# A decoder layer with attention and routed experts: expert choice and gates moved on VectorE, second norm's statistics one slot earlier

## What was changed

`choose` (pick, chosen, base: the one-hot of the two best experts) moves on VectorE from slot k = 1 to k = 9, behind `shares`. The multiplication that makes `gate` moves from GpSimd into `choose`, between pick and chosen; `choose` so waits for `shared`, and TensorE's count waits for the third step of `chose` instead of the second. `second_norm` (the residual sum `y2`, its statistics and their aggregation) moves on VectorE from k = 15 to k = 13, so it comes ahead of the last duo's maxima of the half-step, behind `positions`.

```diff
@@ TensorE, count(b)
-                pe.wait_ge(chose.sem, chose.count(b, 2))
+                pe.wait_ge(chose.sem, chose.count(b, 3))
@@ VectorE, choose(b)
+                dve.wait_ge(shared.sem, shared.count(b))
                 if slotted.due(b - 1):
                     dve.wait_ge(slotted.sem, slotted.count(b - 1))
                     dve.wait_ge(count_mm.sem, count_mm.count(b - 1))
...
                 nc.vector.tensor_tensor(pick[:, :, :, :].rearrange("p c t e -> p t c e"),
                                         expert[:, :].unsqueeze(1).unsqueeze(1).to_broadcast([P, T2, TOP, E]),
                                         which[:, :, 0:TOP].unsqueeze(3).to_broadcast([P, T2, TOP, E]), ALU.is_equal)\
+                  .then_inc(chose.sem, 1)
+                nc.vector.tensor_tensor(gate[:, :, :], grown[:, :, 0:TOP].rearrange("p t c -> p c t"),
+                                        share[:, :].unsqueeze(1).to_broadcast([P, TOP, T2]), ALU.mult)\
                   .then_inc(chose.sem, 1)
@@ VectorE, emit
                     if is_of(CROSS, r) and k == 1:
                         routing_logits(r[1])
-                        choose(r[1])
...
                     if is_of(CROSS, r) and k == 9:
                         shares(r[1])
+                        choose(r[1])
...
-                    if is_of(CROSS, p) and k == 15:
+                    if is_of(CROSS, p) and k == 13:
                         second_norm(p[1])
                     if s is not None and not early(s) and k == 15:
                         values(*s)
@@ GpSimd
-            def gates_of_chosen(b):
-
-                pool.wait_ge(shared.sem, shared.count(b))
-                pool.wait_ge(chose.sem, chose.count(b, 3))
-                ready()
-                nc.gpsimd.tensor_tensor(gate[:, :, :], grown[:, :, 0:TOP].rearrange("p t c -> p c t"),
-                                        share[:, :].unsqueeze(1).to_broadcast([P, TOP, T2]), ALU.mult)\
-                  .then_inc(chose.sem, 1)
...
                 if is_of(CROSS, r):
-                    gates_of_chosen(r[1])
                     spread_positions(r[1])
```

## The program it belongs to

```python
x = _layernorm(x + self_attention(x), axis=-1)
x = _layernorm(x + cross_attention(x, ctx_1024, mask), axis=-1)   # the "second norm"
# routed experts
logits = x_flat @ router_w + router_b
gates = softmax(logits)
_, topk_idx = top_k(gates, 2)
expert_mask = one_hot(topk_idx, 8).sum(1)
pos = cumsum(expert_mask, axis=0) - 1            # place of a token in its expert's queue
expert_mask = expert_mask * (pos < capacity)
# dispatch to (expert, pos), two-layer gelu network per expert, weighted sum by gates
x = _layernorm(x + ffn(x), axis=-1)
```

## Where the time went without the edit

| | |
|---|---|
| time, median of 3 runs | 2148.83 us (2147.91 to 2149.11) |
| the profiled execution's own time | 2147.91 us |
| its span, first to last instruction | 2145.9 us |
| TensorE matmul (PE) busy | 2040.5 us (95%) |
| VectorE (DVE) busy | 1320.8 us (62%) |
| ScalarE (ACT) busy | 989.5 us (46%) |
| GpSimd (POOL) busy | 840.1 us (39%) |
| mean granted TensorE clock | 0.981 |
| stretch 200 to 1382 us: PE, DVE, POOL busy | 1153.45, 951.48, 554.56 us of 1182 |
| same row of the kernel, one round (a SELF and a CROSS half-step) later | 1005.51 us and 1050.92 us |

### Its profile

How to read it: one execution, slowest core, us unless ns; L and a number is a source line. 1 busy time by engine, 2 the same in 40 slices (tenths; PEclk the granted TensorE clock), 3 DMA queues, 4 the chain that set the end, 5 groups by cost and what they waited for, 6 DMA issues and landing times. The chain is left out here.

```text
span 2145.9 us, 55187 instructions
## 1 busy us (share of the span) xinstructions
PE 2040.5 (95%) x21891; PEld 1515.7 (71%) x21891; DVE 1320.8 (62%) x2868; ACT 989.5 (46%) x1515; POOL 840.1 (39%) x1134
## 2 busy tenths in 40 slices
PE   7899999999999999999999999988699999999996
PEld 4667777777776777777777767766478787878785
DVE  6678778788788788787887787865211111111146
ACT  2455555555555555555555555544221212121233
POOL 3333454444544444545444444442412222222144
PEclk8899999999999999999999999998899999999998
DMA  3331112111010111010110100100123323332363
GB/s 97 100 117 51 38 43 78 36 57 43 29 40 29 30 33 38 28 29 26 31 35 28 31 26 24 30 21 17 45 60 85 74 32 85 87 72 32 84 226 149
DMA packets 99532, 118.81 MB, mean 55 GB/s; under 512 B 12144, under 2 KB 92221, under 8 KB 97232
## 3 DMA queue, kind: packets, MB, share of 16 engines
q1 hardware_dynamic: 69856, 83.75, 12.5%
q0 software_dynamic: 17184, 19.66, 5.2%
q10 hardware_dynamic: 12240, 11.88, 1.6%
HBM read 66.11 MB, written 56.12 MB: 57 GB/s over the span
## 5 line engine op out<-in xcount | busy, mean ns | idle before, releaser
L990 DVE TENSOR_REDUCE smax<-ps_s 128x4 f32<-128x1024 f32 x508 | 619.4, 1219 | 232.3 <-PE ps_s L661 227.6
L869 ACT ACTIVATE prob<-ps_e 128x1024 f32<-128x1024 f32 x508 | 519.8, 1023 | 473.2 <-PE ps_e L674 332.9
L1832 ACT ACTIVATE hid<-m_ps_h,b_sb 128x320 f32<-128x320 f32 x256 | 134.7, 527 | 392.5 <-PE m_ps_h L1786 392.5
L661 PE MATMUL ps_s<-stack_kh,stack_q 32*128 32x256 f32 x2032 | 305.6, 307 | 0.8 <-ACT stack_q L858 0.8
L674 PE MATMUL ps_e<-stack_q,stack_kh 32*128 32x256 f32 x2032 | 294.1, 282 | 0.0
L1786 PE MATMUL m_ps_h<-m_cols,w_sb 128*128 128x320 f32 x1024 | 292.6, 435 | 0.6 <-DVE m_cols L1855 0.6
L674 PE MATMUL ps_e<-stack_q,stack_kl 32*128 32x256 f32 x2032 | 290.6, 278 | 0.0
L1803 PE MATMUL m_ps_o<-w_sb,hid 128*128 128x256 f32 x1280 | 279.2, 380 | 1.4 <-DVE m_res L1884 1.4
L661 PE MATMUL ps_s<-stack_kl,stack_q 32*128 32x256 f32 x2032 | 277.0, 279 | 0.0
L1803 PEld LDWEIGHTS m_ps_o<-w_sb,hid 128*128 128x128 f32 x1280 | 243.7, 190 | 35.9 <-DVE m_res L1884 1.8
L1675 POOL DMA_INDIRECT sums_dram<-m_res,m_token x70 | 108.2, 1546 | 399.7 <-DVE m_res L1919 346.5
(11 more groups left out here) (170 smaller groups left out, 3679.3 us busy)
## 6 DMA issues: line engine op xcount, KB each, us to landing
w_sb<-in_w SPq DMA_DIRECT2D x16, 1024.0 KB, 7.2
slot_rows_dram<-w_sb ACTq DMA_DIRECT2D x40, 258.0 KB, 2.7
m_rows<-slot_rows_dram SPq DMA_DIRECT2D x15, 645.0 KB, 4.7
xT<-in_xT SPq DMA_DIRECT2D x32, 256.0 KB, 3.1
ctxT<-in_ctxT SPq DMA_DIRECT2D x32, 256.0 KB, 2.8
x_res<-in_x SPq DMA_DIRECT2D x32, 256.0 KB, 2.9
sums_dram<-x SPq DMA_DIRECT2D x32, 256.0 KB
c_rows<-sums_dram SPq DMA_DIRECT2D x8, 1024.0 KB, 15.7
```

The lines of the kernel that those rows point to most:

```text
L661: return nc.tensor.matmul(out, stack_q[at_side][rows, g, t * P:(t + 1) * P], (stack_kh, stack_kl)[part][at_side][rows, g, :], start=(X == ...
L869: nc.scalar.activation(prob[:, h:h + 2, :].rearrange("p h s -> p (h s)"), shifted[:, :, :, :].rearrange("p h t s -> p (h t s)"), ACT.Exp, ...
L990: nc.vector.tensor_reduce(max_columns(X, p), scores[:, :, :, :], AX.X, ALU.max)\
L1832: nc.scalar.activation(hid[:, m, half * HALF:(half + 1) * HALF], ps_h[:, (2 * m + half) % 4, 0:HALF], ACT.Gelu, bias=b1_sb[:, pe_, m:m + 1 ...
```

## Expected

TensorE, busy 1153.45 of 1182 us, was the bound, so only waits could be won: 0.33 us won less 0.12 lost is 0.21 us a round, over 29 rounds 6.1 us, giving 2142.7 us, range 2138.0 to 2149.0.

## Timing with the edit

Change in run time: +0.86%.

| | before | after |
|---|---|---|
| median | 2148.97 us (2147.91 to 2149.99) | 2168.88 us (2166.44 to 2171.29) |
| span of the profiled execution | 2145.9 us | 2164.9 us |
| PE, DVE, POOL busy, 200 to 1382 us | 1153.45, 951.48, 554.56 us | 1142.84, 979.93, 546.25 us |
| mean granted TensorE clock | 0.981 | 0.980 |

The change made the kernel slower: ratio 1.0086, 95% interval 1.0073 to 1.010, about 20 us. VectorE's busy time rose, although the diff gives it only the small gate multiplication.

What follows compares the result with a forecast made beforehand.

Steps and rivals of the forecast that it cites:

- TensorE is full, and only its waits can be won: TensorE between 200 and 1382 us: busy 1153.45 of 1182 us, so only its waits can be won.
- one of 0.33 us stands at duo 1 of the CROSS half-step: TensorE, every round: duo 1 starts 0.33 us late behind duo 0's late maxima; the change removes this wait.
- The choice of experts: VectorE, new place: four operations of 0.16 to 0.21 us fall into 0.93 us of idle time; worth zero.
- The second norm's move: VectorE, ahead of duo 7's maxima: fills 0.74 us of idle time; duo 0's maxima start near 1025.2, not 1026.02.
- The strongest rival: The 0.33 us wait returns elsewhere while TensorE loses 0.12 us a round: 3.5 us lost, 2152.3 us; no separate chance given.
- The later maxima of duo 7: VectorE: they end near 1024.19 instead of 1023.24, so TensorE starts duo 0 0.12 us later.
- The DMA of the maxima holds duo 4: TensorE ahead of duo 4: the maxima's DMA already holds it for up to 0.48 us.
- GpSimd's saved 0.21 us: GpSimd without the gate multiplication: the 0.21 us saved bears on nothing.

## Review

### Why the prediction was wrong

The prediction said 2142.7 us (2138 to 2149); the kernel took 2168.88 us, where it had taken 2148.97.

A duo is the scores of two heads on TensorE, and a half-step has eight of them, 0 to 7; a round is a SELF and a CROSS half-step. TensorE may not overwrite a duo's scores before VectorE has reduced them to their maxima.

**The main cause.** The moved operations stand beside GpSimd's large reads of SBUF, the on-chip memory. The one-hot comparison `pick` reads two SBUF tensors, 128 x 32 elements. At its old place no GpSimd addition ran and it took 0.19 us. At its new place it starts 0.02 us behind GpSimd's 1.28 us addition of two SBUF tensors (the sum of the turned queries) and ends 0.05 us behind it, so that it takes 1.31 us. The choice then fills not 0.6 but 1.5 us, the maxima behind it start late, and TensorE starts duo 6 of the SELF half-step 0.6 us late in 27 of 29 rounds. With the choice and gates moved alone the kernel took 2163.63 us against 2148.28. With the whole change, and GpSimd's addition only made to wait for the choice, pick took 0.19 us and the kernel 2154.86 us against the change's 2168.88.

The Trainium skill, "SBUF — State Buffer", section "Who interferes with whom", says that a VectorE instruction with two SBUF inputs contends with a GpSimd instruction that reads SBUF, that the lock is exclusive, and that issue order decides who blocks. The trace agrees: pick took 1.31 us when it started behind an addition that was running and 0.19 us without one, and in the same stretch the shares' reduction and reciprocal, with one SBUF input each, took 0.16 and 0.17 us beside GpSimd's earlier addition. A GpSimd instruction blocked by VectorE is not in these rows.

**Point by point.**

- *TensorE is full, and only its waits can be won; one of 0.33 us stands at duo 1 of the CROSS half-step, because the maxima of duo 0 start late.* Right, and the wait was worth a little more. With the second norm moved alone and GpSimd's sum of residual and bias held until the maxima are split, that wait went, duo 1 started 2.77 us behind duo 0 instead of 3.17, and a round fell from 45.51 to 45.17 us; the kernel took 2139.08 us against 2149.13.
- *The choice of experts: four operations of 0.16 to 0.21 us fit into 0.93 us of idle time, so this part is zero.* This step failed, and it turned the sign. The durations were those of the old place, where no GpSimd addition ran; the forecast gives no row of GpSimd at the new place. Moved alone, the choice cost about 15 us. With GpSimd's addition out of the way the step holds: all four ended 0.48 us behind the start of pick, and 0.41 us of idle time was left.
- *The second norm's move makes the maxima of duo 0 start near 1025.2 instead of 1026.02 us.* This failed in the same way. The earlier statistics let GpSimd form the deviation and the sum of residual and bias about 2.4 us earlier: that sum started 3.52 us behind duo 7 of the SELF half-step, where it had been 5.90. It then ran beside the low part of the split maxima (two SBUF inputs, 128 x 16), which took 1.29 us instead of 0.18. The time that had been moved away came back in front of the same maxima, and duo 1 waited 0.36 us. With the norm moved alone a round took 45.59 us, 0.08 more and not 0.21 less.
- *The strongest rival: the wait comes back in another place, at a DMA, and the kernel takes 2152.3 us.* The wait did come back, but at the same duo and through the meeting with GpSimd. With the norm moved alone the kernel took 2156.14 us.
- *The later maxima of duo 7 cost TensorE 0.12 us.* Right in kind, too small: duo 0 came 0.26 us later. The maxima ended at 1038.06 in the trace after, near where the sum had put them, but TensorE started at 1038.27. Its start of duos 0 and 4 came 0.21 us behind the end of the maxima, that of duo 1 only 0.05 us behind. The code has one wait more between the two there, for the row maxima's DMA; that this wait makes the difference was not tried.
- *The DMA of the maxima holds duo 4.* Not shown, and the rows point to VectorE. Maxima of duo 3 and start of duo 4, first before, then after:

```profile
1033.59 1.19 DVE L990 TENSOR_REDUCE smax<-ps_s 128x4 f32<-128x1024 f32 x1
1035.00 0.38 PE L672 MATMUL ps_e<-aux_q,aux_cross 4*128 4x256 f32 x2 [0.48 <-issue]
```

```profile
1047.58 1.19 DVE L990 TENSOR_REDUCE smax<-ps_s 128x4 f32<-128x1024 f32 x1
1048.98 0.38 PE L672 MATMUL ps_e<-aux_q,aux_cross 4*128 4x256 f32 x2 [0.28 <-issue]
```

  The maxima ended at 1034.78 and 1048.77, and duo 4 started 0.22 and 0.21 us behind them. When VectorE's work came earlier, duo 4 came 0.20 us sooner (2.91 us behind duo 3 before, 2.71 after). This part of the gain was not in the sum.
- *GpSimd's saved 0.21 us bears on nothing.* No run here moved the gate multiplication by itself.

**Where the gain went.** In the change each round lost 0.61 us at duo 6 and 0.26 us at duo 0 and got back 0.20 us at duo 4; 0.67 us against the measured 0.65. With both GpSimd sums held, the first until the choice is made and the second until the maxima are split, the same diff took 2137.15 us against 2148.28, nearly twice the predicted gain. There the terms were 0.40 us won at duo 1, 0.26 lost at duo 0 and 0.20 won at duo 4, in sum 0.34 us where the forecast had 0.21; the rounds measured 0.34 to 0.37. So the schedule that was forecast could be had, but its order against GpSimd had to be enforced, and its size had two terms wrong and one missing.

**What stays open.** With the norm moved alone the steady rounds explain 2.3 of the 7.9 us. Most of the rest lies between 1370 and 1600 us, where the last CROSS items follow each other. The granted clock between 1430 and 1460 us was 0.89 there, and 0.94 before, and between 1500 and 1540 us 0.77, and 0.83 before. The times of single executions go with the clock too: at a mean granted clock of 0.981 two executions took 2151.6 and 2151.9 us, at 0.977 and 0.978 the other four took 2156.0 to 2157.2, and the kernel before at 0.981 took 2146.9 to 2148.3. So at the same clock some 4 us are left, and the rest of the 7.9 goes with the lower clock. Whether the moved norm lowers the clock, or the order of work in the last rounds does, was not separated.

### What to carry to other kernels

Before a VectorE operation is moved into another slot, lay GpSimd's timeline beside that slot: here an operation that reads two SBUF tensors and takes 0.19 us alone lasted until the GpSimd addition that it met had ended, mostly 1.31 us. Look also at what the move starts earlier on GpSimd, since that can be the partner of the meeting. If the large GpSimd operation has slack, a semaphore wait that puts it behind the small VectorE one can pay: here two such waits turned a loss of 20 us into a gain of 11.

### What the runs showed of the hardware

The blocked time stands in the trace as the duration of the instruction and not as idle time before it: pick shows 1309 ns at the median and no wait. A tiny instruction with a long and varying duration (191 to 1320 ns for the same shape over the whole execution) is the sign.

GpSimd's second addition follows its first without a gap (1027.89 + 1.28 and 1029.13). In most rounds pick starts just behind the start of the second and waits it out. In one round of the trace after it started earlier, while the first addition still ran (it ended at 567.99). Pick then took 0.36 us, and the gate multiplication behind it, 128 x 4 elements that take 0.15 us elsewhere, waited out the second addition. The choice was as late as in the other rounds:

```profile
567.68 0.36 DVE L1159 TENSOR_TENSOR pick<-expert,which 128x32 f32<-128x32 f32 x1
567.96 1.29 DVE L1163 TENSOR_TENSOR gate<-grown,share 128x4 f32<-128x4 f32 x1
```

```profile
567.95 1.28 POOL L1262 TENSOR_TENSOR m_rows<-m_rows 128x512 f32<-128x512 f32 x1
```

It isn't only operations with two inputs. The cast of the maxima (one SBUF input) took 0.31 instead of 0.17 us when it met the tail of a GpSimd addition; timeline after, DVE and POOL, the addition ends at 1026.21 and the cast at 1026.24:

```profile
1025.93 0.31 DVE L999 CAST smax_parts<-smax 128x16 fp32r<-128x16 f32 x1
```

```profile
1024.94 1.27 POOL L1260 TENSOR_TENSOR padded<-m_rows 128x512 f32<-128x512 f32 x1 [7.74 <-issue]
```

And the kernel before had a meeting of its own: the normalisation (one SBUF tensor, two scalars per partition) took 1.36 us for its two instructions beside the sum of residual and bias, and 0.72 us after, where they no longer met. Timeline before, DVE and POOL:

```profile
1027.15 1.36 DVE L1076 TENSOR_SCALAR x<-y,mv,rstd 128x256 f32<-128x256 f32 x2
```

```profile
1026.78 1.26 POOL L1312 TENSOR_TENSOR x1b<-x,bias_o 128x512 f32<-128x512 f32 x1
```
